# Scores of a per-token attention as 64-row, 32-column products in eight tiles of the array

### What is the reference?

```python
def modulated_linear(x, s, aff_w, aff_b, w, b):
    style = s @ aff_w.T + aff_b
    w_mod = w[None, :, :] * style[:, None, :]
    demod = jax.lax.rsqrt(jnp.sum(w_mod * w_mod, axis=2) + EPS)
    w_mod = w_mod * demod[:, :, None]
    return jnp.einsum('bni,boi->bno', x, w_mod) + b

kx = modulated_linear(x, s, k_aff_w, k_aff_b, k_w, k_b)
kx = kx.reshape(B, N, H, D)                       # H = D = 16
q = k = v = kx
scores = jnp.einsum('bnhd,bnjd->bnhj', q, k) / math.sqrt(D)
A = jax.nn.softmax(scores, axis=-1)
out = jnp.einsum('bnhj,bnjd->bnhd', A, v).reshape(B, N, F)
x = x + modulated_linear(out, s, o_aff_w, o_aff_b, o_w, o_b)
# adapter
w_down = down_project[None] * dg[:, None, :] + db[:, None, :]
act = jax.nn.relu(jnp.einsum('bsd,bdh->bsh', x, w_down))
w_up = up_project[None] * ug[:, None, :] + ub[:, None, :]
x = x + jnp.einsum('bsh,bhd->bsd', act, w_up)
```

### What was edited?

The 128 rows of a score product hold two pairs of groups `a`; the columns for one pair take only the 64 rows of that pair, the other rows being zero there. Each product becomes two, `g` = 0 and 1, over 64 rows with the 32 columns of its pair, so that there are 128 products per element in eight tiles (two of rows by four of columns). The first product of each half keeps all 128 rows. A bank of `ps_scores` now holds one `g` with both halves of the tokens, in the order q, a, b, j. So the softmax works by `g` and waits for the scores of both halves, and its tiles keep their sizes (128x512) in another order. The products of `attend` stay as they are.

```diff
@@ -114,7 +114,7 @@
         key_k = sb("key_k", NB, NA, HP, NR, PAIRS)
         val = sb("val", NU, HP, NR, PAIRS)
         val_k = sb("val_k", NA, NU, HP, NR, PAIRS)
-        row_max = sb("row_max", NB, NQ * NA)
+        row_max = sb("row_max", 2, NQ * NA // 2 * NB)
         probs = sb("probs", NQ, NA, NB, H)
         row_sum = sb("row_sum", NQ, NA, NB)
         row_inv = sb("row_inv", NQ, NA, NB)
@@ -128,7 +128,8 @@
         x1T_by_u = x1T[:, :, :].rearrange("p x n -> p (x n)").rearrange("p (u b m n) -> p u b m n", u=NU, b=NB, m=KC)
         hid = sb("hid", TOK)
 
-        ps_scores = pb("ps_scores", NB, NQ, NA, H)
+        ps_scores = pb("ps_scores", 2, N)
+        score_at = ps_scores[:, :, :].rearrange("p g (q a b j) -> p g q a b j", q=NQ, a=2, b=NB)
         ps_proj = pb("ps_proj", NB, NU * F)
         ps_adapter = pb("ps_adapter", NT, N)
         ps_att = pb("ps_att", 2, N)
@@ -272,6 +273,10 @@
         @block.tensor
         def _(pe):
 
+            def row_half(first, g):
+
+                return slice(0, P) if first else slice(g * 64, (g + 1) * 64)
+
             def styles(ko):
 
                 pe.wait_ge(style_in_sb, 16)
@@ -340,14 +345,17 @@
                         pe.wait_ge(dve_key_q_ready, b + 1)
                     if e >= 1:
 
-                        pe.wait_ge(probsT_ready, after(e + -1, 2, b + 1))
+                        pe.wait_ge(probsT_ready, after(e + -1, 2, 2))
                     for q in range(NQ):
                         for c in range(NC_):
-                            r = c * NQ + q
-                            last = nc.tensor.matmul(
-                                ps_scores[c * SLOTS:(c + 1) * SLOTS, b, q].rearrange("p a j -> p (a j)"),
-                                key_q[:, b, r].rearrange("p u h -> p (u h)"),
-                                key_k[:, b, :, :, r].rearrange("p a x l -> p (a x) l"), start=True, stop=True)
+                            for g in range(2):
+                                r = c * NQ + q
+                                part = row_half(q == 0 and c == 0 and g == 0, g)
+                                last = nc.tensor.matmul(
+                                    score_at[c * SLOTS:(c + 1) * SLOTS, g, q, :, b],
+                                    key_q[part, b, r].rearrange("p u h -> p (u h)"),
+                                    key_k[part, b, 2 * g:2 * g + 2, :, r].rearrange("p a x l -> p (a x) l"),
+                                    start=True, stop=True)
                     last.then_inc(scores_mm, 1)
 
             def transpose_probs(e):
@@ -356,7 +364,7 @@
                 for half in range(2):
                     for i in range(QH):
                         last = nc.tensor.transpose(
-                            ps_scores[:, half].rearrange("p q a h -> p (q a h)")[:, i * P:(i + 1) * P],
+                            ps_scores[:, half, i * P:(i + 1) * P],
                             probs[:, half * QH + i].rearrange("p a b j -> p (a b j)"), ident[:, :])
                     last.then_inc(probsT_mm, 1)
 
...
@@ -554,7 +562,7 @@
 
             def exponentials(e, b):
                 act.wait_ge(shifted, after(e, 2, b + 1))
-                part = probs[:, :, :, b, :].rearrange("p q a j -> p (q a) j")
+                part = probs[:, :, 2 * b:2 * b + 2].rearrange("p q a b j -> p q (a b j)")
                 nc.scalar.activation(part, part, ACT.Exp, scale=D ** -0.5).then_inc(exps_ready, 1)
 
             def place_probs(e, half):
@@ -565,7 +573,7 @@
                 for b in range(NB):
                     last = nc.scalar.activation(
                         probsT[:, half * QH:(half + 1) * QH, :, :, b, :].rearrange("p q c u h -> p (q c u) h"),
-                        ps_scores[:, half].rearrange("p q a h -> p (q a) h"), ACT.Copy, scale=bit_mask[:, b:b + 1])
+                        ps_scores[:, half].rearrange("p (r h) -> p r h", h=H), ACT.Copy, scale=bit_mask[:, b:b + 1])
                 last.then_inc(probsT_ready, 1)
 
             def output_weights(e):
...
@@ -792,16 +800,18 @@
                     nc.vector.transpose(val[:, u].rearrange("p x r l -> p x l r"),
                                         ps_proj[:, :, u * F:(u + 1) * F].rearrange("p b (j d) -> p d b j", d=D)).then_inc(val_ready, 1)
 
-            def softmax_shift(e, b):
-
-                dve.wait_ge(scores_mm, after(e, 2, b + 1))
-                score = ps_scores[:, b].rearrange("p q a j -> p (q a) j")
-                nc.vector.tensor_reduce(row_max[:, b], score, AX.X, ALU.max).then_inc(max_ready, 1)
-                dve.wait_ge(max_ready, after(e, 2, b + 1))
+            def softmax_shift(e, g):
+
+                dve.wait_ge(scores_mm, after(e, 2, 2))
+                score = ps_scores[:, g].rearrange("p (r j) -> p r j", j=H)
+                nc.vector.tensor_reduce(row_max[:, g], score, AX.X, ALU.max).then_inc(max_ready, 1)
+                dve.wait_ge(max_ready, after(e, 2, g + 1))
                 if e >= 1:
                     dve.wait_ge(probsT_mm, after(e - 1, 2, 2))
-                nc.vector.tensor_tensor(probs[:, :, :, b, :].rearrange("p q a j -> p (q a) j"), score,
-                                        row_max[:, b].unsqueeze(2).to_broadcast([P, NQ * NA, H]),
+                nc.vector.tensor_tensor(probs[:, :, 2 * g:2 * g + 2].rearrange("p q a b j -> p q (a b) j"),
+                                        score.rearrange("p (q r) j -> p q r j", q=NQ),
+                                        row_max[:, g].rearrange("p (q r) -> p q r", q=NQ).unsqueeze(3).to_broadcast(
+                                            [P, NQ, 2 * NB, H]),
                                         ALU.subtract).then_inc(shifted, 1)
 
             def row_sums(e):
```

More of the change, by code:

```diff
@@ L428, in last_down @@
                     for b in range(NB):
-                        last = nc.tensor.matmul(ps_scores[b * HID:(b + 1) * HID, u].rearrange("p q a h -> p (q a h)")[:, 0:P],
+                        last = nc.tensor.matmul(ps_scores[b * HID:(b + 1) * HID, u, 0:P],
                                                 w_down[:, k, :], x1T_by_u[:, u, b, k, :],
@@ L620, in last_hidden @@
                 act.wait_ge(down_mm, after(e, 1, u + 1))
-                nc.scalar.activation(hid[:, u * P:(u + 1) * P], ps_scores[:, u].rearrange("p q a h -> p (q a h)")[:, 0:P],
+                nc.scalar.activation(hid[:, u * P:(u + 1) * P], ps_scores[:, u, 0:P],
                                      ACT.Relu).then_inc(hid_ready, 1)
```

### What does the profiler show before the change?

One profiled execution on the slowest core, in us unless ns is written; L12 is line 12 of the kernel. 1 busy time (PEld: TensorE's weight loads), 2 busy tenths in 40 slices (PEclk: granted clock), 3 DMA queues, 4 the chain that ended last, 5 costly groups with the idle time before them and its releaser, 6 DMA issues.

```text
span 153.7 us, 5990 instructions
## 1 busy us (share of the span) xinstructions
PE 138.4 (90%) x2562; PEld 100.8 (66%) x2562; DVE 118.6 (77%) x187; ACT 107.2 (70%) x182; POOL 59.4 (39%) x71
## 2 busy tenths in 40 slices
PE   6899975876998999999999999999999999996960
PEld 3598653764486847774787578757875787564840
DVE  0040998989488979798979897999799977798541
ACT  3167337993697878886988698869986998563110
POOL 8910340550064830583058305830573057304200
PEclk9999999999999999999999999999999999999999
DMA  4920044203840774079306820682068102910304
GB/s 119 294 100 0 0 141 104 73 9 87 254 145 4 210 214 109 0 201 245 83 0 194 252 83 2 192 255 82 2 191 245 61 2 52 262 48 0 136 0 136
DMA packets 8525, 17.64 MB, mean 115 GB/s; under 512 B 1208, under 2 KB 3128, under 8 KB 8512
## 3 DMA queue, kind: packets, MB, share of 16 engines
q1 hardware_dynamic: 8080, 16.42, 38.0%
q10 hardware_dynamic: 432, 1.05, 1.7%
HBM read 9.05 MB, written 4.22 MB: 86 GB/s over the span
## 4 chain that ended last, share of the span: by engine, by line
PE 82%; DVE 8%; issue 4%; ACT 2%; DVEq 0%; POOL 0%; POOLq 0%; ACTq 0%
PE ps_proj L328 18%; PE ps_att L397 17%; PE ps_att L374 10%; PE ps_scores L347 9%; PE ps_att L389 5%; PE ps_scores L358 5%; PE ps_adapter L452 5%; PE ps_adapter L463 4%; PE ps_proj L286 2%; PE ps_att L419 2%; PE ps_adapter L296 2%; DVE key_k L784 2%; DVE keyT L765 1%; DVE att L824 1%; DVE att_n L867 1%
## 5 line engine op out<-in xcount | busy, mean ns | idle before, releaser
L705 POOL TENSOR_TENSOR key_q<-keyT,bit_mask 128x512 f32<-128x512 f32 x30 | 32.1, 1089 | 62.2 <-DVE keyT L765 62.2
L597 ACT ACTIVATE key_k<-keyT 32x512 f32<-32x512 f32 x58 | 36.5, 629 | 5.6 <-DVE keyT L765 5.1
L328 PE MATMUL ps_proj<-w_k,xT 128*128 128x256 f32 x128 | 33.3, 406 | 2.0 <-ACT ps_proj L552 2.0
L328 PEld LDWEIGHTS ps_proj<-w_k,xT 128*128 128x128 f32 x128 | 24.6, 203 | 5.6 <-issue 2.1
L397 PE MATMUL ps_att<-attT,w_o 128*128 128x512 f32 x56 | 25.8, 604 | 1.5 <-ACT attT L605 0.7
L566 ACT ACTIVATE probsT<-ps_scores,bit_mask 128x512 f32<-128x512 f32 x32 | 19.3, 681 | 1.6 <-PE ps_scores L358 1.5
L347 PE MATMUL ps_scores<-key_k,key_q 128*32 128x64 f32 x1024 | 17.2, 219 | 2.1 <-issue 1.0
L347 PEld LDWEIGHTS ps_scores<-key_k,key_q 128*32 128x32 f32 x1024 | 15.5, 108 | 4.8 <-issue 3.4
L397 PEld LDWEIGHTS ps_att<-attT,w_o 128*128 128x128 f32 x56 | 10.1, 189 | 12.7 <-issue 10.2
L374 PEld LDWEIGHTS ps_att<-val_k,probsT 128*32 128x32 f32 x1024 | 15.1, 108 | 3.4 <-issue 3.0
L374 PE MATMUL ps_att<-val_k,probsT 128*32 128x64 f32 x1024 | 16.7, 219 | 0.4 <-issue 0.4
(11 more groups left out here) (77 smaller groups left out, 190.4 us busy)
## 6 DMA issues: line engine op xcount, KB each, us to landing
xT<-in_x SPq DMA_DIRECT2D x8, 512.0 KB, 3.3
val_k<-val SPq DMA_DIRECT2D x32, 128.0 KB, 2.4
out<-out_sb SPq DMA_DIRECT2D x16, 256.0 KB, 2.8
row_bc<-batch_rows SPq DMA_DIRECT2D x8, 320.0 KB, 4.6
key_row_bc<-batch_rows SPq DMA_DIRECT2D x6, 128.0 KB, 4.4
adapter_sb<-in_adapter ACTq DMA_DIRECT2D x1, 513.0 KB, 7.8
wT<-in_wT ACTq DMA_DIRECT2D x2, 256.0 KB, 4.9
style_sb<-in_style SPq DMA_DIRECT2D x1, 262.0 KB, 4.0
```

What stands on the lines that cost most here:

```text
L328: last = nc.tensor.matmul(ps_proj[:, b, u * F:(u + 1) * F], xT[:, k, t * P:(t + 1) * P], w_k[:, k, :], start=False, stop=(k == KC - 1), sk ...
L597: last = nc.scalar.activation(key_k[part, b, a], keyT[part, b], ACT.Copy)
L705: last = nc.gpsimd.tensor_tensor(key_q[:, b, :, u, :].rearrange("p r (x l) -> p x r l", l=PAIRS), keyT[:, b], bit_mask[:, u:u + 1].unsquee ...
```

### What were the times without the change?

| | before |
|---|---|
| time, median of three runs | 155.98 us |
| time of the profiled execution | 155.67 us |
| its span, first to last instruction | 153.7 us |
| TensorE matmul busy | 138.4 us (90%) |
| VectorE busy | 118.6 us (77%) |
| ScalarE busy | 107.2 us (70%) |
| GpSimd busy | 59.4 us (39%) |
| chain that ended last, share of TensorE | 82% |
| granted TensorE clock | 0.999 |

### Did it help?

Slower: a run takes 11.0% more time than it did.

The changed kernel took 173.84 us (median of four runs, 171.36 to 174.46), 1.110 times the kernel before (95% interval 1.103 to 1.117).

What follows compares the result with a forecast made beforehand. The prediction took ScalarE's emptying of attT and VectorE's last output, not the scores, to set the period. A gain of at most 0.1 us times seven elements, under 1 us, or break-even gave 156.0 us, range 154.4 to 165.0.

Steps and rivals of the forecast that it cites:

- What bounds the kernel where the change acts: Before the output projection: ScalarE empties attT until 85.15, projection starts 85.39 regardless of faster scores; gain under 1 us.
- The softmax would not mind waiting for both halves: Softmax start: VectorE is in its last output until 85.38, so waiting for both halves of the scores costs nothing.
- 256 records in about 1.0 us, or 2 us if the pairs come 8 ns apart: Scores: half the hold time, twice the tiles, 1.0 us instead of 2.08; spacing near 8 ns would just break even.
- The drain at the products that use 128 rows: Scores, where the first product uses 128 rows: drains could add a little; no size given.
- No term for the first pass through the instructions: Whole kernel: at most 0.1 us gained per element, times seven; late instructions at the first pass given no size.
- No term for a lower clock: TensorE work: the prediction named no clock change and gave it no size.
- The rival with its price: Scores: issue or weight loading keeps pairs at 15 ns, 256 take 3.9 us, time about 168 us; slower overall: 0.34.

### Why was the prediction wrong?

The main cause of the 11% is the doubled number of score products, and with it of their instructions, and not the 64-row tiles or the new order of the softmax: in each later step the 256 records take 3.03 us where 128 took 2.08, and at the first pass through them the instructions arrive late. Splitting the products of the kernel before in two, with 128 rows and the old order kept, brought the loss back in parts: 160.4 us with the split ahead of the loop alone, 166.7 us with the split in the loop alone (the kernel before: 156). The changed kernel with every product put back to 128 rows took 173.7 us, as long as with 64-row tiles. The changed kernel with undivided products and only the new order and waits of the softmax took 155.5 us, as long as before.

**What bounds the kernel where the change acts: not tried.** The prediction said that ScalarE's emptying of attT, and not the scores, would hold the output projection, so that faster scores would gain less than 1 us. No run here made the scores faster, so whether the gain would have been nil stays open. What the runs show is the other side: there was no slack either, and of scores longer by 0.95 us all came through to the step.

**The softmax would not mind waiting for both halves: right.** That part of the change alone, with scores of 2.08 us, left the step at 15.4 us and the time at 155.5 us.

**256 records in about 1.0 us, or 2 us if the pairs come 8 ns apart: wrong, and this is one of the two steps that failed.** The prediction halved the time in a tile, doubled the tiles, and called a spacing of 8 ns break-even. In the undisturbed stretches the trace does show two starts every 16 to 17 ns, 8.25 ns for a pair of weight load and matmul, which alone would make 2.1 us. Yet the stage takes 3.03 us:

```profile
97.34 3.03 PE L354 MATMUL ps_scores<-key_k,key_q 128*32 128x32 f32 x256
```

The drain at the products that use 128 rows, which "could add a little", was given no size: adding two more of them to an element lengthened each step by 0.43 us, 0.21 us apiece. The Trainium skill, TensorEngine Tiling (Array Packing), Key Properties, says that a change of tiling mode drains TensorE; the trace agrees, with a gap of 123 ns ahead of such a product and one of 126 ns behind it. With the two such products of an element that is some 0.4 us; the other 0.5 us or so is the length of the last record and uneven stretches at the end of the first half and between the halves. Without any row tile there is no drain, but the records are 10.4 to 11.9 ns apart, and the stage is 3.12 us. So each step is longer by 1.13 us, some 6.8 us in six.

**No term for the first pass through the instructions: the other step that failed, and the larger miss.** The prediction charged each element the same and multiplied by seven. In the trace, some 12 of the 19 us are lost ahead of the loop and in its first two passes: about 5.5 us of it idle on issue, about 5.4 us in work at the lower clock. The two longest gaps:

```profile
38.18 1.51 PE L354 MATMUL ps_scores<-key_k,key_q 64*32 64x32 f32 x123 [2.37 <-issue]
...
64.92 0.79 PE L354 MATMUL ps_scores<-key_k,key_q 64*32 64x32 f32 x69 [2.34 <-issue]
```

In both gaps a 16 KB block arrives on one of the queues that carry instructions, and the engine goes on 1.3 to 1.4 us later. That this queue is TensorE's shows in the count of its blocks: 7 in the kernel before, 9 with 512 more instructions of TensorE ahead of the loop, 8 with the split in the loop alone. With the products of elements 0 and 1 undivided again, and the loop left as changed, the gap of 2.37 us was gone and the time was 165.3 us. The scores of an element are 512 instructions in the changed kernel and ran in about 3 us where the instructions were there; ahead of the loop the blocks came some 4 us apart (starting at 31.7, 35.8 and 39.6 us), and from one gap to the next TensorE issued 127 and 128 pairs, one block's worth. The Trainium skill, Runtime: NRT & Kernel Launch, Instruction fetch mechanics, says that instructions come in blocks of 16 KiB, 256 instructions each, and that the cost of a block is mostly hidden. The trace agrees on the blocks, and on the steady passes of the loop, which bring no new ones; at the first pass the cost is not hidden, 2.37 us in the longest gap.

**No term for a lower clock.** The prediction has none; before, the mean granted clock was 0.999. In the changed kernel it was half, 0.50, from 38.4 to 48.7 us, right after the idle time that ends at 38.18, and again behind the gap in the loop; eight records of the output projection took 6.04 and 5.23 us there, and 3.69 us at the full clock. These two alone are 3.9 us. In all six profiles with gaps of over 1 us on issue a stretch at half the clock begins within some 2 us of one; the kernel before and the one with the new order alone have no such gap, and no such stretch between 25 and 150 us. What sets the length is not shown: with every product put back to 128 rows, the same gap was 2.07 us, the stretch behind it 3.4 us, and the eight records took 3.70. Nor does the mean clock of an execution tell its time: the fastest of the changed kernel, 171.36 us, had 0.916, the profiled one 0.947 at 174.46.

**The rival with its price.** It had the scores at 3.9 us, because the pairs come no faster than their 15 ns, and the time at 168 us. The direction was right, its reason was not: the pairs did come faster, and most of the loss was not in the steady steps. That its 168 lies within 6 us of the measured 173.8 is luck.

**What stays open.** What sets 8.25 ns for a pair in eight tiles and 10.4 ns or more in four was not settled. The weight loads of 32 columns one after another are ruled out at 14 ns or more by the spacing in four tiles. What sets the 4 us between two blocks of instructions was not tried. By their ratios the two parts of the split, measured alone on the kernel before, add 3.6 and 10.3 us, 14 in all and not the 17 of the change; their intervals are 1.4 and 2.2 us to either side. In the profiled executions the spans grew by 6.7 and 12.5 us, 19.2 in all, and by 19.0 with the change. So whether the two parts together cost more than their sum was not settled.

### To carry to other kernels

Splitting a product costs instructions twice: at the first pass they have to arrive, and here TensorE, at 128 pairs of instructions in 1.5 us, outran blocks that came some 4 us apart. Look in the profile for idle time on issue in code that runs for the first time, and for the count of instruction blocks, before multiplying a cost per element by the number of elements. And read a shape's gain only where the spacing of the records shows it: products of half the columns and half the rows, twice as many in twice the tiles, left the stage 46% longer (3.03 us against 2.08).

### Unexpected in the hardware

A gap of 2.37 us in which TensorE waited for instructions was followed by 10.3 us at half the clock, in which the transposes and the output projection took 3.3 us longer. The gap alone does not set that length: with 128-row products in the same places a gap of 2.07 us was followed by 3.4 us at half the clock, and in the kernel before, where TensorE stood idle for 1.96 us ahead of 24.86, the clock stayed full. One product of 128 rows among products of 64 rows costs 0.21 us, as much as 25 pairs of the others at 8.25 ns. Records of products of 64 rows start two at a time, one in each row half, every 16 to 17 ns. The loop's instructions come once: in the changed kernel no block of them arrives on TensorE's queue between 70 and 156 us, over more than four passes.
